# Gather once per tile in the second edge pass, then copy tiles to steps by register-addressed transfers

### What does this kernel compute?

```python
x_src = (node_embeddings @ W_src + b_src).reshape(num_nodes, H, D)
x_dst = (node_embeddings @ W_dst + b_dst).reshape(num_nodes, H, D)
e = edge_emb[edge_type].reshape(-1, H, D)
combined = jax.nn.leaky_relu(x_src[src] + x_dst[dst] + e, negative_slope=0.2)
logits = jnp.einsum('ehd,hd->eh', combined, att)
mx = jax.ops.segment_max(logits, dst, num_segments=num_nodes)
ex = jnp.exp(logits - mx[dst])
sums = jax.ops.segment_sum(ex, dst, num_segments=num_nodes)
attn = ex / jnp.maximum(sums[dst], 1e-12)
msg = x_src[src] * attn[..., None]
agg = jax.ops.segment_sum(msg, dst, num_segments=num_nodes)
```

### Which lines change?

GpSimd gathers each of the 831 tiles once, into a new ring of 18 quads of tiles. SyncE (SP) then copies, for every step, the step's tile from that ring to the ring of steps, which shrinks from 16 quads to 12: 4 transfers of 128 rows of 528 bytes for a quad, each with its slot read into a register. The slots are worked out by GpSimd during `nodes0`. GpSimd tells SP that a quad of tiles is in ("landed") after three gathers of the quad that follows, and waits for copies before it overwrites a tile. SP copies a quad four turns ahead of its use or as soon after that as its waits allow. TensorE waits for the copies. The indices of the second pass, now by tile, come straight from an input (`srcT`), so the work that spread them over the steps is gone. The buffer of results that leave for the joins holds 2 quads instead of 4, and leaves every 2 quads.

```diff
-RQ = 16
+RQ, RT = 12, 18
+BQ1 = 2
+FORE = 4
@@ nodes0
-                sp.dma_start(k.index1, k.d_index1).then_inc(index_in, 16)
+                sp.dma_start(k.index1[:, 0:sz.tiles], io["srcT"]).then_inc(index_in, 16)
+                sp.wait_ge(slotted, 1)
+                sp.dma_start(k.tile_block[2:3, :], slot_i).then_inc(index_in, 16)
...
+            @block.gpsimd
...
+                p(G.tensor_copy(tile_f, k.tile_block[0:1, :]))
+                p(G.tensor_scalar(slot_i, tile_f, 1.0 / ring, None, ALU.mult))
...
@@ edges1, sync
+                def expand(c):
+
+                    if c % 4 == 0:
+                        held["slots"] = load_steps(nc, k, ET.SP, 2, c * QS, 4)
+                        _, held["last_tiles"] = nc.values_load_multi_w_load_instructions(
+                            k.tile_block[0:1, c * QS + QS - 1:(c + 4) * QS:QS], engines=(ET.SP,), min_val=0,
+                            max_val=sz.tiles - 1)
+                    if c >= RQ:
+                        sp.wait_ge(sums, 2 * (c - RQ + 1))
+                    if c >= 4:
+                        sp.wait_ge(expanded[c % 4], 16 * QS * (c // 4))
+                    sp.wait_ge(landed, held["last_tiles"][c % 4] + 1)
+                    for t in range(QS):
+                        sp.dma_start(rows[:, c % RQ * QS + t, :].unsqueeze(1),
+                                     tiles[:, bass.ds(held["slots"][c % 4 * QS + t], 1), :]).then_inc(expanded[c % 4], 16)
...
+                for c in range(FORE):
+                    expand(c)
                 for c in range(TURNS):
+                    if live(c + FORE):
+                        expand(c + FORE)
@@ edges1, gpsimd
-                for c in range(sz.quads):
-                    if c >= RQ:
-                        pl.wait_ge(sums, 2 * (c - RQ + 1))
+                def land(q):
+
+                    u, n = q % RT, min(QS, sz.tiles - q * QS)
+                    before = QS * ((sz.quads + RQ0 - 1 - u) // RQ0) if u < RQ0 else 0
+                    pl.wait_ge(rows_in[u], 16 * (before + QS * (q // RT) + n))
+                    pl.sem_inc(landed, QS)
+
+                far = (QS + sz.nb) // QS
+                copied = far - 3
+                for q in range(sz.tile_quads):
+                    if q >= RT:
+                        for c in range(copied, min(q - RT + 1 + far, sz.quads)):
+                            pl.wait_ge(expanded[c % 4], 16 * QS * (c // 4 + 1))
+                            copied = c + 1
                     apart(pl, k.passed)
-                    for t in range(QS):
+                    for t in range(min(QS, sz.tiles - q * QS)):
+                        if t == QS - 1 and q:
+                            land(q - 1)
                         nc.gpsimd.indirect_dma_start(
-                            rows[:, c % RQ * QS + t, :], None, k.d_table1,
-                            bass.IndirectOffsetOnAxis(ap=index1[:, c * QS + t:c * QS + t + 1], axis=0))\
-                            .then_inc(rows_in[c % RQ], 16)
+                            tiles[:, q % RT * QS + t, :], None, k.d_table1,
+                            bass.IndirectOffsetOnAxis(ap=index1[:, q * QS + t:q * QS + t + 1], axis=0))\
+                            .then_inc(rows_in[q % RT], 16)
...
@@ edges1, tensor
-                    pe.wait_ge(rows_in[c % RQ], 16 * QS * (c // RQ + 1))
+                    pe.wait_ge(expanded[c % 4], 16 * QS * (c // 4 + 1))
```

More of the change, by code:

```diff
@@ L109, in __init__ @@
         self.joins = math.ceil((self.etiles + self.nb - 1) / JB) * JB
+        self.tile_quads = math.ceil(n_tiles / QS)
 def program(nc, io, sz):
@@ L138, in sb @@
             return ctx.enter_context(nc.sbuf_tensor(name, shape, dt))
-        self.tile_block = sb("tile_block", [2, S], I32)
+        self.tile_block = sb("tile_block", [3, S], I32)
         self.iden = sb("iden", [P, P])
@@ L174, in __init__ @@
         self.retired = []
-        self.gathered0 = [ctx.enter_context(nc.semaphore(f"gathered0{u}")) for u in range(RQ0)]
-        self.gathered = [ctx.enter_context(nc.semaphore(f"gathered{u}")) for u in range(RQ)]
+        self.gathered = [ctx.enter_context(nc.semaphore(f"gathered{u}")) for u in range(RT)]
         self.meta_in = ctx.enter_context(nc.semaphore("meta_in"))
@@ L186, in __init__ @@
         self.d_table0 = dr("d_table0", (nbp * BN * 2, 3 * D))
-        self.d_index1 = dr("d_index1", (P, S), I32)
         self.d_type2 = dr("d_type2", (S, P), BF16)
@@ L341, in schedule_out @@
         sp.wait_ge(sched, n)
-        sp.dma_start(k.tile_block[:, :], k.d_sched[:, :]).then_inc(late, 16)
+        sp.dma_start(k.tile_block[0:2, :], k.d_sched[:, :]).then_inc(late, 16)
         sp.wait_ge(type_rows, 1)
@@ L455, in edge_rows @@
     both_f = cut([P, C, P])
-    index1 = sb("index1", [P, S], I32)
     srcf = cut([P, C, P])
@@ L467, in edge_rows @@
     p_s = [banks[2 + u][:, :].rearrange("p (a b) -> p a b", b=P) for u in range(2)]
-    p_b = p_c
     vec, edge_major, ent_out, rows_done, ends_in, sched2, out, sched2_out, turned, kept, numbered = (sem(m) for m in (
@@ L556, in on_vector @@
         v(V.tensor_copy(k.part[:, :], no[:, :]))
-        for j, (dst, ps) in enumerate(((k.code, p_c), (index1, p_s), (k.index0, p_b))):
+        for j, (dst, ps) in enumerate(((k.code, p_c), (k.index0, p_s))):
             for u in range(2):
@@ L565, in on_tensor @@
         pe.wait_ge(kept, 1)
-        for src, ps in ((code, p_c), (srcf, p_s), (both_f, p_b)):
+        for src, ps in ((code, p_c), (both_f, p_s)):
             for u in range(2):
-                if src is both_f:
-                    pe.wait_ge(edge_major, u + 1)
                 for c in range(4 * u, min(4 * u + 4, C)):
@@ L593, in on_sync @@
                      allow_slow_non_contiguous=True).then_inc(sched2_out, 16)
-        sp.wait_ge(edge_major, 6)
+        sp.wait_ge(edge_major, 4)
         sp.wait_ge(out, 16 * 4)
         sp.sem_inc(emptied, 1)
-        sp.dma_start(k.d_index1, index1[:, :]).then_inc(out, 16)
     def join_tables(sp):
@@ L607, in joins_loaded @@
     def joins_loaded(sp):
-        sp.wait_ge(out, 16 * 8)
+        sp.wait_ge(out, 16 * 7)
     return dict(sync=on_sync, join_tables=join_tables, joins_loaded=joins_loaded, gpsimd=on_gpsimd, vector=on_vector, tensor=on_tensor,
@@ L914, in on_tensor @@
                 if b == 0:
-                    pe.wait_ge(edge_major, 6)
+                    pe.wait_ge(edge_major, 4)
                     pe.wait_ge(scaled_w, 1)
@@ L992, in load_steps @@
         k.tile_block[which:which + 1, bass.ds(s0, n)], engines=(eng,), min_val=0,
-        max_val=(k.sz.nb if which else k.sz.tiles) - 1, skip_runtime_bounds_check_because="clamped where it is worked out")
+        max_val=(k.sz.tiles, k.sz.nb, RT * QS)[which] - 1, skip_runtime_bounds_check_because="clamped where it is worked out")
     return vals
@@ L1043, in edges0 @@
         feat_in = [sem(f"feat_in{u}") for u in range(6)]
-        rows_in = k.gathered0
+        rows_in = k.gathered
         oht_built, times, points = sem("oht_built"), sem("times"), sem("points")
@@ L1495, in nodes0 @@
         types_out, types_in = sem("types_out"), sem("types_in")
-        index_in = sem("index_in")
+        index_in, place, slotted = sem("index_in"), sem("place"), sem("slotted")
+        tile_f, low = cut([1, sz.steps]), cut([1, sz.steps])
+        slot_i = cut([1, sz.steps], I32)
         x1_out, rows_out = [sem(f"x1_out{u}") for u in range(2)], [sem(f"rows_out{u}") for u in range(2)]
@@ L1531, in _ @@
                 sp.wait_ge(types_in, 16)
-                sp.wait_ge(index_in, 16)
+                sp.wait_ge(index_in, 32)
+            @block.gpsimd
+            def _(pl):
+                G = nc.gpsimd
+                p = Chain(pl, place)
+                ring = RT * QS
+                p(G.tensor_copy(tile_f, k.tile_block[0:1, :]))
+                p(G.tensor_scalar(slot_i, tile_f, 1.0 / ring, None, ALU.mult))
+                p(G.tensor_copy(low, slot_i))
+                p(G.tensor_scalar(low, low, -float(ring), None, ALU.mult))
+                p(G.tensor_tensor(tile_f, tile_f, low, ALU.add))
+                p(G.tensor_scalar(low, tile_f, 0.0, float(ring), ALU.is_lt, ALU.mult))
+                p(G.tensor_tensor(tile_f, tile_f, low, ALU.add))
+                p(G.tensor_scalar(low, tile_f, float(ring), -float(ring), ALU.is_ge, ALU.mult))
+                p(G.tensor_tensor(tile_f, tile_f, low, ALU.add))
+                G.tensor_copy(slot_i, tile_f).then_inc(slotted, 1)
             @block.vector
@@ L1860, in edges1 @@
         cut = Carve(k.pair)
+        tiles = cut([P, RT * QS, W])
         rows = cut([P, RQ * QS, W])
-        bound = [cut([P, 4 * QS, W]) for u in range(2)]
+        bound = [cut([P, BQ1 * QS, W]) for u in range(2)]
         node = [sb(f"node{u}", [P, NQ * QS * P], BF16) for u in range(2)]
@@ L1890, in edges1 @@
         kept, bound_out = sem("kept"), [sem(f"bound_out{u}") for u in range(2)]
-        vec = sem("vec")
```

(38 more changed lines are left out.)

### What did one profiled run look like?

The page is one execution under the profiler, slowest core; times in us unless marked ns, Lnnn a source line. Parts: engine busy times, 40 slices in busy tenths (PEclk is TensorE's granted clock), DMA queues, the critical chain, the costliest instruction groups (busy, mean ns, idle before and its releaser), DMA issues. The chain is left out here.

```text
span 2956.5 us, 49159 instructions
## 1 busy us (share of the span) xinstructions
PE 2356.7 (80%) x12193; PEld 1793.7 (61%) x12193; DVE 2349.5 (79%) x5939; ACT 1420.8 (48%) x4380; POOL 1805.2 (61%) x1904
## 2 busy tenths in 40 slices
PE   4884999999999999998699767777677766777766
PEld 1342777777777777776445456666566666666655
DVE  7654899999999999999678657767777777777768
ACT  2542555555555555555467553434343433343337
POOL 2003777777777777774300077777777777777745
PEclk9877999999999999999799988888888898888879
DMA  6677767677777777774201243333333333333231
GB/s 121 140 224 210 207 204 203 205 204 204 206 203 205 206 204 206 204 205 131 78 17 34 61 100 75 85 85 86 85 83 74 86 85 85 86 81 76 69 66 44
DMA packets 254566, 387.00 MB, mean 131 GB/s; under 512 B 71192, under 2 KB 170050, under 8 KB 250580
## 3 DMA queue, kind: packets, MB, share of 16 engines
q0 software_dynamic: 86432, 239.62, 30.1%
q1 hardware_dynamic: 133142, 130.82, 17.1%
q10 hardware_dynamic: 34718, 13.43, 1.9%
HBM read 342.74 MB, written 40.92 MB: 130 GB/s over the span
## 5 line engine op out<-in xcount | busy, mean ns | idle before, releaser
L1936 POOL DMA_INDIRECT pair<-d_table,pair x884 | 843.9, 955 | 518.4 <-issue 255.4
L1136 POOL DMA_INDIRECT pair<-d_table,index x884 | 841.7, 952 | 279.5 <-issue 256.8
L2097 PE MATMUL e_p_x<-pair,iden 128*128 128x264 f32 x884 | 333.3, 464 | 287.2 <-issue 219.9
L2054 ACT COPY pair<-e_p_r 122x264 f32<-122x264 f32 x442 | 165.1, 374 | 624.1 <-PE e_p_r L2123 619.2
L1367 PE MATMUL e_p_x<-big,e_oht 128*128 x1768 | 455.1, 380 | 0.0
L1367 PEld LDWEIGHTS e_p_x<-big,e_oht 128*128 128x128 f32 x1768 | 337.5, 191 | 45.7
L1962 DVE SCALAR_TENSOR_TENSOR e_prod<-e_p_x,e_att 128x512 f32<-128x512 f32 x221 | 152.8, 691 | 248.2 <-PE e_p_x L2099 223.9
L2097 PEld LDWEIGHTS e_p_x<-pair,iden 128*128 128x128 f32 x884 | 156.4, 221 | 317.8 <-issue 273.7
L2099 PEld LDWEIGHTS e_p_x<-big,e_oht 128*128 128x128 f32 x1768 | 321.9, 226 | 43.6
L2099 PE MATMUL e_p_x<-big,e_oht 128*128 x1768 | 321.4, 312 | 0.0
L1313 ACT COPY e_bound<-e_p_r 122x272 f32<-122x272 f32 x442 | 164.4, 384 | 324.5 <-PE e_p_r L1391 290.1
(11 more groups left out here) (391 smaller groups left out, 4146.3 us busy)
## 6 DMA issues: line engine op xcount, KB each, us to landing
e_node<-d_node SPq DMA_DIRECT2D x28, 960.0 KB
e_node<-d_node SPq DMA_DIRECT2D x111, 240.0 KB
d_table<-pair SPq DMA_DIRECT2D x54, 360.0 KB, 4.4
pair<-d_table,index POOLq DMA_INDIRECT x884
pair<-d_table,pair POOLq DMA_INDIRECT x884, 2.5
e_feat<-in_edge_attr ACTq DMA_DIRECT2D x442, 16.0 KB
e_feat<-in_edge_attr SPq DMA_DIRECT2D x442, 16.0 KB
e_gate<-d_gate SPq DMA_DIRECT2D x56, 64.5 KB
```

The costliest lines, as they stand in the source:

```text
L1136: nc.gpsimd.indirect_dma_start(rows[:, c % RQ0 * QS + t, 0:3 * D], None, k.d_table0, bass.IndirectOffsetOnAxis(ap=k.index0[:, c * QS + t:c ...
L1936: nc.gpsimd.indirect_dma_start(rows[:, c % RQ * QS + t, :], None, k.d_table1, bass.IndirectOffsetOnAxis(ap=index1[:, c * QS + t:c * QS + t ...
L2097: M(x[:, 2 * h:2 * h + 2, 0:W], k.iden[:, :], rows[:, r + 2 * h:r + 2 * h + 2, :], start=True, stop=False)
```

### How long did it take before?

| what | us |
|---|---|
| time, median of 3 runs | 2954.32 |
| the profiled execution: its own time | 2958.19 |
| the profiled execution: its span | 2956.5 |
| first gather of the second edge pass starts | 1692.3 |
| last gather of the second edge pass starts | 2804.4 |
| TensorE busy, of 400 us (2100 to 2500) | 286.72 |
| VectorE busy, of the same 400 us | 296.00 |
| ScalarE busy, of the same 400 us | 160.09 |
| GpSimd busy, of the same 400 us | 303.10 |

### What was predicted before the run?

The prediction took GpSimd's issue of gathers to bound the second edge pass. Its sum was 2954 - 66 + 20 + 4 = 2912, less a few us for shorter index preparation: 2908 us, range 2882 to 2960 us.

### Faster or slower?

Run time went up by 1.2%.

The kernel after takes 2991.12 us (median of 4 runs, 2982.31 to 3001.58), the kernel before 2956.35 us (median of 4, 2951.77 to 2960.61): the ratio is 1.0119, with a 95% interval of 1.0081 to 1.0158. It is slower, by about 35 us; 46 us faster was forecast.

The account below looks back on a forecast made before the run.

Parts of the forecast that it names:

- What bounds the pass: Second edge pass: GpSimd's issue of gathers bounds it, 1.24 us each, 884 of them making 1100 us.
- The 53 gathers saved: Second edge pass, GpSimd: 53 fewer gathers at 1.24 us each save 66 us.
- rows were late for the other engines: Second edge pass: TensorE and VectorE stand some 200 us in each 1000 because rows are late.
- SP keeps up: SP in the second pass: four copies with register work take some 2 us of a quad's 4.7 us.
- the DMA engines are crowded but not full: Second pass: 113000 copied rows add about 0.4 of the DMA engines' time to the 0.36 now used.
- the size of GpSimd's stall at a node load: GpSimd's wait for landings, second pass: 0.5 to 1 us at each node load, 15 to 25 us in all.
- The way to the other side: Second pass: late gathers stall GpSimd 0.5 us in each of 208 quads, about 2990 us; slower by over 0.2%: 0.19.
- Latency at the start and the end: Second pass, start and end: the copies' latency adds 4 us.
- The shorter preparation of indices: Preparation of the second pass's indices: shorter work takes a few us off, from 2912 to 2908 us.

### Why was the prediction wrong?

**What bounds the pass: right.** The prediction said that GpSimd's issue of gathers, 1.24 us each, bounds the second edge pass, and that TensorE and VectorE could go faster. With GpSimd's wait moved out of the way, and the change otherwise whole, 831 gathers took 1044.1 us from first to last, 1.258 us each, and the kernel took 2901.09 us. The 53 gathers saved are worth the 66 us forecast: the pass is 68 us shorter than the 1112.1 us of before. That rows were late for the other engines was an inference, as the waits of before put TensorE's idle time down to "issue" and name no transfer; in the run with the wait moved VectorE's wait for TensorE fell from 200.4 to 131.0 us in 1000, so there was room.

**SP keeps up, and the DMA engines are crowded but not full: right on the average, with both sizes off.** The prediction gave SP some 2 us for a quad's four copies with their register work. A copy's issue took 0.51 us, not the 0.32 us of the first pass's smaller loads, so the four took 2.5 us, and reading slots and tile numbers into registers took some 3.4 us more once in four quads: about 3.3 us of a quad's 5. SP kept up all the same, as it stood 253.1 us in the second pass waiting for news of landings. The prediction added 0.4 of the DMA engines' time to the 0.36 in use. Between 2100 and 2500 us the share rose from 0.36 to 0.57, and to 0.62 with the wait moved, so 0.21 to 0.26 came on top. The sum had used the mean price of a packet of that queue, 61 ns; by the shares of the two pages the 127184 packets that the queue carries more took about 30 ns each. But the average hides the stretch that counts. The DMA view of the kernel after for 2235 to 2246 us, one node load, shows the engines in 40 slices and the queues' shares:

```profile
DMA  3576695897959399969996989999999999999973
...
q1 hardware_dynamic: 1635, 1.75, 76.3%
q0 software_dynamic: 221, 0.47, 18.6%
```

For some 10 us the engines are nearly full, three quarters of it SP's queue (node load and copies), under a fifth the gathers. The same view of the kernel before for 2211 to 2222 us, also one node load, has room left:

```profile
DMA  0091990898959359948959599937698110800074
...
q1 hardware_dynamic: 219, 1.08, 43.7%
q0 software_dynamic: 276, 0.60, 28.3%
```

The Trainium skill, in "DMA: Bandwidth & Descriptors", section "Queues, rings and completion order", states that each DMA engine takes turns between the queues at the granularity of packets. The trace agrees that gathers are slowed and not shut out: 0.47 MB of theirs moved in those 11 us.

**The step that failed: the size of GpSimd's stall at a node load.** The prediction named the mechanism: GpSimd's own wait for a quad's landing stands three gathers, 3.7 us, behind that quad's last gather, and a node load delays the landing. It put 0.5 to 1 us on each, 15 to 25 us in all. Measured were 28 stalls of 2.4 to 4.4 us, 90 us beyond the usual gaps. The price was guessed from the median landing of 2.5 us and a small addition; with a node load of 960 KB under way and copies behind it, a quad had landed only 8.0 us after the issue of its last gather began. (The views count a landing from the start of the issue, and from there the wait stands 4.7 us off, not 3.7; the stall is the rest, 3.3 us, and the usual gap.) That the median was the wrong figure could be seen in the trace of the kernel before, in the view of the gathers' line from 1750 to 2750 us, of those gathers whose landing it tells:

```profile
DMA to landing us min/median/max: 2.4/2.5/8.3
```

The 90 us are more than the 66 saved, and that is the main cause of the slower kernel. Three runs show it. With only the wait moved four gathers later the stalls vanished and the kernel took 2901.09 us, 90 us less. With only the node loads cut to one row, from the third on, the stalls at them vanished too, and the kernel took 2913.21 us. And the kernel before, without any copy, became 50 us slower (3004.44 us) when only the wait was added to it.

**The way to the other side: the right time for another reason.** The prediction's slow case, 2990 us, had gathers landing late in nearly every quad, at 0.5 us in each of 208. Its own terms do not give that figure: these 104 us on top of the 2908 make 3012, and some 2990 only if they stand in place of the 20 us of stalls and the 4 us of latency. The time is 2991.12 us, but that is luck: the quads between node loads have no stall at all.

**Smaller terms.** Latency at the start and the end was put at 4 us. From the last gather to the end it is 9.8 us more than before, and 9.1 us more with the wait moved: TensorE begins its last quad 13.7 us after the last gather's start, where before it was 3.8 us. The trace divides the 13.7 us: 3.6 until SP issues the copies of the last quad but one (the landing and the news of it), 2.5 for these four, 3.7 in which SP reads the next slots and tile numbers into registers, 2.4 for the last four copies and 1.4 until TensorE begins. So 3.7 us of this path are register reading, which the prediction had put at nothing there; no run took it out. The shorter preparation of indices, put at a few us less, shows nothing: from the first pass's first gather to the second's the kernel after took 3.4 us more than the kernel before; the runs with the wait moved and with the small node loads, which have the same preparation, took 1.1 and 7.2 us more, and the kernel before with the wait added 1.4 us more.

The sum from measured terms, of the profiled executions: 68 saved, 90 lost in stalls (22 together; the pass itself measures 21), 9.8 at the end, 3.4 ahead of the pass, and 9.0 that the change did not cause; 44 us, against 43.3 measured.

### What carries over to other kernels?

A wait put into the instruction stream of the engine that bounds a stage is priced by the slowest landing, not by the median one: look for the largest transfer that shares the DMA engines, and give the wait at least that much distance. Here three gathers of distance (3.7 us) lost 90 us and seven (8.7 us) lost nothing; the news came one quad later, and the pass still ran at GpSimd's pace. The Trainium skill, in "DMA: Bandwidth & Descriptors", section "Rules for kernel authors", advises to issue a transfer early and wait on its semaphore late; these two runs show what late has to mean beside a 960 KB load.

### What did the runs show of the hardware?

GpSimd's pace is steady: a gather of 128 rows of 528 bytes cost it 0.94 us and a 0.30 us gap whether the DMA engines were at 0.36 or at 0.62 of their time. What was not expected is how far a gather's landing can move. In the kernel before it was 2.5 us by the median and 8.3 us at the longest between 1750 and 2750 us. In the two stalls shown, a quad had landed about 7.1 us after the issue of its last gather began beside a 960 KB load alone, and 8.0 us beside the same load with copies of 66 KB behind it.
